# Four dense runs of edge groups, counts as bytes, rows loaded straight for float32r

### What is the reference?

```python
agg = segment_sum(x[src], dst);  h = agg + x                       # layer 0, over the edges
h1 = relu(batchnorm(h @ W1 + b1));  u = relu(h1 @ W2 + b2)         # hidden width 1024
x = layernorm(x + u)
norm = dinv[src] * dinv[dst]                                       # dinv = 1/sqrt(degree + 1)
for W, b in three layers:                                          # layers 1 to 3
    h = relu(segment_sum((h @ W.T)[src] * norm, dst) + b)
return layernorm(x + h)
```

### Which lines change?

`DENSE` gets four runs, of 15, 15, 15 and 7 groups, 52 of the 104, so 52 groups are sparse in layers 1 to 3. Lengths, tile counts and block counts become lists by run (DG, DT, NSG = 8, 8, 8, 4); there are 416 tiles in 28 blocks, each with 3 or 4 groups of layer 0, and 196 steps a layer, of which the 49 of the last run have counts of 4 blocks. `ENDS` becomes 9, 23, 37, 44. With the same rule as before, STEPS_AT gives 3 or 4 steps to a group (4 or 5 in the first ten of layer 1) and 7 half steps to each of groups 38 to 44.

The counts (`ablk`, `ad_d`, `abuf`) are uint8 in place of bfloat16. The rows are no longer cast: `hbuf` is declared float32r, loaded through a float32 view, and read by the matmuls; `taken` is gone, TensorE waits for the load itself, and a part of `hbuf` is loaded again after the step that read it (`s_step`). load_rows is issued behind the step k and no longer behind step k + 2. Steps 0 and 1 are widened during the MLP stage. In layer 0 the degree counts and a copy of `place` (`placeb`, made by ScalarE ahead of the strips) are bfloat16. TB (one-hot buffers) goes from 4 to 6.

The diff, cut to its core:

```diff
-DENSE = ((0, 15), (36, 51), (72, 87))
+DENSE = ((0, 15), (29, 44), (58, 73), (84, 91))
...
-    ENDS = [15, 33, NSP - 8]
+    ENDS = [9, 23, 37, NSP - 8]
...
-            k = 2 + (d * NSG + g) * 4
+        for g in range(NSG[d]):
+            k, e = (2 + n * (NG - 3) // NS for n in (S0[d] + g, S0[d] + g + 1))
...
-            LATE_AT[k] += range(t0, t0 + 4)
-            EARLY_AT[k + 1] += range(t0 + 4, t0 + 6)
-            LATE_AT[k + 1] += range(t0 + 6, t0 + 8)
-            EARLY_AT[k + 2] += range(t0 + 8, t0 + 10)
-            LATE_AT[k + 2] += range(t0 + 10, t0 + 12)
-            EARLY_AT[k + 3] += range(t0 + 12, t1)
+            at = t0
+            for here, n in ((LATE_AT[k], 5), (EARLY_AT[k + 1], 3), (LATE_AT[k + 1], 3)) if e - k == 3 else (
+                    (LATE_AT[k], 4), (EARLY_AT[k + 1], 2), (LATE_AT[k + 1], 2), (EARLY_AT[k + 2], 2), (LATE_AT[k + 2], 2)):
+                here += range(at, min(at + n, t1 - 1))
+                at = min(at + n, t1 - 1)
+            EARLY_AT[e - 1] += range(at, t1)
...
-    ad_d = nc.dram_tensor("ad_d", (ND, P, NSG, NB * P), BF16).ap()
+    ad_d = nc.dram_tensor("ad_d", (ND, P, MSG, NB * P), U8).ap()
...
-        TB = 4
+        TB = 6
...
-        ablk = part(vreg, NBP * P // 2).bitcast(BF16).rearrange("p (b n) -> p b n", n=P)
+        ablk = part(vreg, NBP * P // 4).bitcast(U8).rearrange("p (b n) -> p b n", n=P)
...
-        hbuf = sb("hbuf", [P, BLOCKS, HALVED * D])
-        taken = sb("taken", [P, 2, HALVED * D], F32R)
+        hbuf = sb("hbuf", [P, BLOCKS, HALVED * D], F32R)
...
             def keep_strips(a, i):
                 g = aggs[a]
+                wait(act, g["sum"], i - 1)
+                if a == 0:
+                    act.wait_ge(g["hot"], i + 1)
+                    act.copy(placeb[:, i % 2, :, :], place[:, i % 2, :, :])
                 act.wait_ge(g["strip"], i + 1)
-                wait(act, g["sum"], i - 1)
...
             def load_rows(n, e, stored_by):
-                wait(act, s_wide, (n - 1) * BLOCKS + l1)
+                wait(act, s_step, (n - 1) * BLOCKS + l1)
...
             def widen(k):
-                if bl in (0, FRONT):
-                    act.wait_ge(s_rl[bl // FRONT], (n + 1) * 16)
                 wait(act, s_step, k - 1)
-                act.copy(wide[:, k % 2, :, :], abuf[n % 2][:, :, bl * P:(bl + 1) * P])
-                act.copy(taken[:, k % 2, :], hbuf[:, bl, :]).then_inc(s_wide, 1)
+                ns = NSG[k // NB % ND]
+                act.copy(wide[:, k % 2, 0:ns, :], abuf[n % 2][:, 0:ns, bl * P:(bl + 1) * P]).then_inc(s_wide, 1)
...
             def feed(k, stored_by):
-                k += 2
                 n, bl = k // BLOCKS, k % BLOCKS
-                if k < 3 * STEP:
-                    widen(k)
-                    if bl in (FRONT - 1, BLOCKS - 1) and n + 1 < 3 * ND * DLOADS:
-                        load_rows(n + 1, bl // FRONT, stored_by)
+                if k + 2 < 3 * STEP:
+                    widen(k + 2)
+                if bl in (FRONT - 1, BLOCKS - 1) and n + 1 < 3 * ND * DLOADS:
+                    load_rows(n + 1, bl // FRONT, stored_by)
...
+                if r == MLOAD + 4:
+                    widen(0)
+                    widen(1)
...
             def dense_step(a, d, b):
+                n, bl = k // BLOCKS, k % BLOCKS
+                if bl in (0, FRONT):
+                    pe.wait_ge(s_rl[bl // FRONT], (n + 1) * 16)
                 pe.wait_ge(s_wide, k + 1)
...
-                        for q in range(2):
-                            n1 = min(4 * q + 4, NSG)
+                        for q in range(-(-NSG[d] // 4)):
+                            n1 = min(4 * q + 4, NSG[d])
-                                            taken[:, k % 2, e * D + h * P:e * D + (h + 1) * P],
+                                            hbuf[:, bl, e * D + h * P:e * D + (h + 1) * P],
```

More of the change, by code:

```diff
@@ L10 @@
 I32 = mybir.dt.int32
+U8 = mybir.dt.uint8
 U32 = mybir.dt.uint32
@@ L61, in gnn_kernel @@
     ND = len(DENSE)
-    DG = DENSE[0][1] - DENSE[0][0]
-    DT = DG * TILES
-    NSG = -(-DT // SUPER)
+    DG = [g1 - g0 for g0, g1 in DENSE]
+    DT = [n * TILES for n in DG]
+    NSG = [-(-n // SUPER) for n in DT]
+    G0, T0, S0 = ([sum(n[:d]) for d in range(ND + 1)] for n in (DG, DT, NSG))
+    NT, NS, MSG = T0[ND], S0[ND], max(NSG)
     STEP = ND * NB
-    assert all(g1 - g0 == DG and g1 < NG for g0, g1 in DENSE) and 4 < NSG <= 8
+    assert all(g1 < NG for g0, g1 in DENSE) and 4 < NSG[0] and MSG <= 8
     SPARSE = [k for k in range(NG) if not any(g0 <= k < g1 for g0, g1 in DENSE)]
@@ L202, in gnn_kernel @@
         strips = sb("strips", [P, 2, HALVES * D])
-        counts = sb("counts", [P, 2, HALVES])
+        counts = sb("counts", [P, 2, HALVES], BF16)
+        placeb = sb("placeb", [P, 2, HALVES, WIN], BF16)
         shift = sb("shift", [P, NG, HALVES])
@@ L527, in store_block @@
                 sp.wait_ge(s_ba, LAST[g] + 1)
-                sp.dma_start(ad_d[g // NSG, :, g % NSG, :],
+                d = max(d for d in range(ND) if S0[d] <= g)
+                sp.dma_start(ad_d[d, :, g - S0[d], :],
                              ablk[:, 0:NB, :].rearrange("p b n -> p (b n)")).then_inc(s_bst, 16)
@@ L798, in _ @@
                     act.wait_ge(s_degl, 32)
[L799 removed]
+                    act.wait_ge(s_bst, 16 * NS)
                     load_block(0)
@@ L820, in _ @@
                         k = step_of(*step)
-                        ahead = ((k + 2) // BLOCKS + 1) // (ND * DLOADS) + 1 > a
+                        ahead = (k // BLOCKS + 1) // (ND * DLOADS) + 1 > a
                         feed(k, (s, ORDER1, STORES[a]) if ahead else (rows, order, STORES[a - 1]))
@@ L918, in group_sums @@
                         ins = pe.matmul(ps[0:1, 5, DH * WIN:DH * WIN + WIN], counts[:, i % 2, u:u + 1],
-                                        place[:, i % 2, u, :], start=(u == 0), stop=(u == HALVES - 1))
+                                        placeb[:, i % 2, u, :], start=(u == 0), stop=(u == HALVES - 1))
                 ins.then_inc(g["sum"], 1)
@@ L1169, in tile_rows @@
                 dve.tensor_tensor(over, rowt[:, P:P + NG], least[:, 1, :], ALU.subtract)
-                top, low, gap = (t.rearrange("p (d t) -> p d t", d=ND) for t in (tops, lows, past))
-                step(dve.tensor_tensor(gap[:, :, 0:DT - 1], top[:, :, 0:DT - 1], low[:, :, 1:DT], ALU.subtract))
+                step(dve.tensor_tensor(past[:, 0:NT - 1], tops[:, 0:NT - 1], lows[:, 1:NT], ALU.subtract))
                 dve.tensor_scalar(offs[:, :], off, 0.0, float(P - SPAN), ALU.max, ALU.min)
-                for n, t in enumerate((off, wide, less, gap[:, :, 0:DT - 1], span, under, over)):
-                    ins = dve.tensor_reduce(worst[:, n:n + 1], t, mybir.AxisListType.XY if n == 3 else AX_X, ALU.max)
+                for n, t in enumerate((off, wide, less, past[:, 0:NT - 1], span, under, over)):
+                    ins = dve.tensor_reduce(worst[:, n:n + 1], t, AX_X, ALU.max)
                 step(ins)
@@ L1408, in _ @@
             for a in range(1, 4):
-                s, r, done = fast[a], 0, (a - 1) * ND * NSG
+                s, r, done = fast[a], 0, (a - 1) * NS
                 make_hot(a, 0, SPARSE[0])
@@ L1429, in _ @@
                                               ALU.add).then_inc(s_dacc, 1)
-                        done += NSG
+                        done += NSG[d]
                         dve.wait_ge(s_dacc, done)
```

65 lines of the change are left out of this document (31 added, 34 removed).

### What did one profiled run look like?

How to read it: one execution, slowest core, us unless ns; L and a number is a source line. 1 busy time by engine, 2 the same in 40 slices (tenths; PEclk the granted TensorE clock), 3 DMA queues, 4 the chain that set the end, 5 groups by cost and what they waited for, 6 DMA issues and landing times.

```text
span 3186.5 us, 46357 instructions
## 1 busy us (share of the span) xinstructions
PE 2396.0 (75%) x15792; PEld 1752.1 (55%) x15792; DVE 1331.7 (42%) x3395; ACT 1286.8 (40%) x2083; POOL 2216.7 (70%) x2323
## 2 busy tenths in 40 slices
PE   3666667666666679878888877778798777888985
PEld 2444444443444467756666655556575555666663
DVE  6666666666566356611313132122141412322414
ACT  0333333333333245544455534445454344454440
POOL 6777777777777700177777775777777767777775
PEclk9888888888888789998999989889998988898987
DMA  4455554454555459877878877778787777777864
GB/s 135 160 175 173 173 174 159 152 173 154 174 173 175 149 197 348 297 252 255 311 275 300 292 260 237 243 249 319 268 308 271 247 247 248 255 277 253 299 215 133
DMA packets 338457, 729.62 MB, mean 229 GB/s; under 512 B 45859, under 2 KB 181497, under 8 KB 329243
## 3 DMA queue, kind: packets, MB, share of 16 engines
q0 software_dynamic: 111216, 318.91, 31.2%
q10 hardware_dynamic: 124112, 231.65, 20.6%
q1 hardware_dynamic: 102875, 175.86, 15.6%
HBM read 592.65 MB, written 133.57 MB: 228 GB/s over the span
## 4 chain that ended last, share of the span: by engine, by line
PE 54%; issue 14%; DVE 14%; DMA 8%; ACT 4%; DVEq 3%; ACTq 1%; POOL 0%; SPq 0%
PE ps L1044 24%; PE ps L914 8%; PE ps L896 7%; PE ps L952 5%; PE ps L962 4%; DVE vreg L1228 4%; DMA hbuf<-parts_d 3%; PE ps L1031 2%; DMA xs<-in_x_dram 2%; DVE vreg L1216 2%; PE ps L926 2%; DMA xs<-x_d 2%; PE ps L918 1%; DVEq L1222 1%; DMA ad_d<-vreg 1%
## 5 line engine op out<-in xcount | busy, mean ns | idle before, releaser
L606 POOL DMA_INDIRECT ring<-table_d,idx x1416 | 1355.0, 957 | 497.1 <-issue 429.8
L606 POOL DMA_INDIRECT ring<-in_x_dram,idx x832 | 845.9, 1017 | 260.7 <-issue 251.9
L1044 PE MATMUL ps<-wide,taken 128*128 128x512 f32 x3528 | 967.6, 425 | 16.7 <-issue 12.3
L1044 PEld LDWEIGHTS ps<-wide,taken 128*128 128x128 f32 x3528 | 687.0, 203 | 240.8 <-issue 87.8
L769 ACT CAST wide<-abuf 128x1024 fp32r<-128x1024 bf16 x441 | 461.5, 1047 | 527.3 <-PE ps L1044 468.7
L896 PE MATMUL ps<-ring,hot 128*32 128x256 f32 x4496 | 359.4, 443 | 368.9 <-issue 327.7
L1189 DVE TENSOR_TENSOR acc<-acc,ps 128x256 f32 x281 | 116.5, 415 | 986.8 <-PE ps L914 985.0
L896 PEld LDWEIGHTS ps<-ring,hot 128*32 128x32 f32 x4496 | 140.1, 121 | 513.0 <-issue 440.8
L914 PE MATMUL ps<-place,strips 128*128 128x128 f32 x2248 | 352.9, 307 | 91.5 <-ACT strips L650 64.7
L914 PEld LDWEIGHTS ps<-place,strips 128*128 128x128 f32 x2248 | 329.8, 219 | 139.4 <-ACT strips L650 90.9
L726 ACT CAST vreg<-ps 128x600 bf16<-128x600 f32 x360 | 224.6, 664 | 329.1 <-PE ps L926 196.9
(11 more groups left out here) (128 smaller groups left out, 1766.3 us busy)
## 6 DMA issues: line engine op xcount, KB each, us to landing
abuf<-ad_d ACTq DMA_DIRECT2D x63, 1792.0 KB, 9.3
hbuf<-parts_d ACTq DMA_DIRECT2D x63, 1024.0 KB
hbuf<-parts_d ACTq DMA_DIRECT2D x63, 768.0 KB
ad_d<-vreg SPq DMA_DIRECT2D x24, 1568.0 KB, 6.4
parts_d<-vreg SPq DMA_DIRECT2D x72, 512.0 KB, 5.3
h_d<-ureg SPq DMA_DIRECT2D x23, 1024.0 KB, 10.0
ureg<-h_d POOLq DMA_DIRECT2D x23, 1024.0 KB, 8.3
ring<-table_d,idx POOLq DMA_INDIRECT x1416
```

The lines of the kernel that those rows point to most:

```text
L606: pool.indirect_dma_start(out=ring[:, i % SLOTS, j, :], out_offset=None, in_=table[0:N, :], in_offset=at).then_inc(g["rows"][i % SLOTS], 16)
L1044: ins = pe.matmul(ps[:, 2 + 4 * q + h, 0:(n1 - 4 * q) * P].rearrange("p (s n) -> p s n", n=P), taken[:, k % 2, e * D + h * P:e * D + (h + ...
```

### How long did it take before?

| | |
|---|---|
| three runs | 3200.41, 3195.92, 3193.79 us; median 3195.92 |
| the profiled execution | 3188.35 us, its span 3186.5 us (first to last instruction) |
| busy share of the span | TensorE 75%, VectorE 42%, ScalarE 40%, GpSimd 70% |
| mean granted TensorE clock | 0.884 of full |
| DMA | 729.6 MB, mean 229 GB/s |
| first stage (layer 0) | gathers from 11.6 to 1110 us |
| layers 1 to 3 | gathers from 1341 to 3160 us |

### Faster or slower?

The edit saved 5.0% of the run time.

| | before | after |
|---|---|---|
| median of 8 runs each | 3194.86 us (3187.81 to 3201.19) | 3034.88 us (3028.31 to 3042.96) |
| ratio | | 0.9498, 95% interval 0.9483 to 0.9514 |
| profiled execution, its span | 3188.35, 3186.5 us | 3031.97, 3029.9 us |

The forecast was 3036 us. A smaller part of it is luck too: the profiled execution was forecast at 3028 us and took 3032, and the median lies 2.9 us above it, where the forecast added 7.6.

The account below looks back on a forecast made before the run. GpSimd's back-to-back gathers were taken to bound the kernel. Profiled 3188.4 us - 211 + 3 x 10 for the layers + (10 + 3 + 8) for the first stage = 3028; with 7.6 to the median, 3036 us, range 2975 to 3135.

Parts of the forecast that it names:

- GpSimd sets the pace: Layers: gathers stay back to back at 10.06 us a group, 523 us a layer against TensorE's 504.
- 211 us removed: Layers: seven sparse groups fewer in each, 70.4 us of gathering a layer, 211 us over three.
- 30 us given back by the layers: Layers: TensorE's lateness costs 10 us a layer, three times, bounds 0 and 50 a layer.
- The lateness of the fourth run: Run of half steps: TensorE leaves it up to 18 us late, some 7 more from the runs before.
- the limit of the ring, 25 us: Gather ring of four groups: GpSimd stops only when TensorE is beyond 25 us late.
- Waits for dense rows, 0 to 7 us a run and the fourth worse: TensorE on hbuf loads: 0 to 1 us a load in runs one to three, longest in the half steps.
- The rival of row loads: Layers: every first part about 2 us late, 37 us a layer, 3117 us in all; chance 20%.
- The second cast counted at nothing: ScalarE's row cast (L770, 271 us) goes; it lay beside TensorE, which waited 4.5 us for it: 0.
- The first stage, 21 us: First stage: 10 us given back, 3 us more setup, 8 us for longer gathers.
- Byte adds at 0.72: First stage, VectorE: every add into byte counts takes 0.72 us instead of 0.577, 50 us over 360 tiles.
- VectorE's slack: First stage: 102 us more VectorE work set against 118.4 us in which TensorE waits for gathered rows.
- the first rival: Layers: give-back stays near nothing, 0 to 20 us, as the ring swallows the fourth run; some 2995 us; chance 15%.

Follow-up runs that it names:

- three runs: Changed kernel with the three old dense runs (15, 15, 15) and their ends, bytes, direct rows and bf16 degree counts kept: 3227.07 us, ratio 1.0082 to the kernel before.

### Why the prediction came out, and where it missed

**GpSimd sets the pace: right.** Its gathers stay 0.30 us apart in all layers, but for 1.8 us of stops in layer 3: 524.1 us for 52 groups in layer 1, 10.08 a group. The sum had TensorE 19 us short of it a layer; halving the gathers shows 15 to 20.

**211 us removed: right** (211.5 with the same cuts).

**30 us given back by the layers: half of it.** Measured 4.4 in the table waits and 10.1 behind the last gather. The lateness of the fourth run was sized well, 18 us and 7 from the runs before: the lag grew by 21.1, 15.6 and 18.5 us to 25.5, 21.1 and 30.2. So was the limit of the ring, 25 us: at 25.5 GpSimd was not stopped, at 29 to 30 it was, 0.51 and 1.32 us. The term missed was the end of it. The last seven groups gave back 17 and 16 us of the 20 in layers 1 and 2, which leaves almost nothing, but only 9 in layer 3: there each light group carries the serial chain shown above, 10.6 us long, and can't catch up on a gather pace of 10.06.

**Waits for dense rows, 0 to 7 us a run and the fourth worse: right in place, high in size.** 27.5 us in 22 waits over all three layers, the longest 3.58 us in the half steps. The rival of row loads, 2 us for every first part, would have 84 x 2 = 168. The transfer is just fast enough: with twice the bytes of counts there are 78.1 us of it and the time is 29 us worse.

**The second cast counted at nothing: true of the kernel before only.** With three runs its removal brings nothing that shows; with four, putting it back, with the old place of the loads, costs some 33 us. The prediction looked for the cover of the cast in the rows of the old kernel, where 147 full steps hid it, and did not ask what hides it in 49 half steps, which need the same 256 KB of rows and the same cast for half of the products. Since the change takes it away, the forecast was not hurt. The step would have failed in a forecast of four runs alone.

**The first stage, 21 us: measured 40.9, the one real miss.** It was 3 for setup (0.3), 10 for a chain that overtakes GpSimd (2.6 us of stops; it was 1.2) and 8 for longer gathers: 40.1. The step that failed is "if this grows with the tiles, 50 x 56 / 360 = 8 us". Tiles alone, in bf16, gave 864.6 - 845.9 = 19 us, and the byte adds 886.0 - 864.6 = 21 more (26 at three runs, up to 30 on one chip). The term was scaled by the number of tiles, where the time counts in which VectorE is at adds and one-hots, and this grew, by the earlier trace rows, by 56 x (0.577 + 0.662) = 69 us and, with bytes, by 90 more (416 x 0.217).

I had taken from the Trainium skill's "SBUF — State Buffer", section "Who interferes with whom", that byte adds, having no two-port mode, add nothing. By rows they cost 21 to 30 us, and all adds 62. The same section has a VectorE instruction with two SBUF inputs contend with a GpSimd instruction that reads SBUF, and a gather does read its row numbers from `idx`; the trace agrees with that half. It infers that generating a transfer's descriptors is not touched by such an add; here the measurement differs, and decides. Which port or lock it is, no run shows.

**Byte adds at 0.72: 0.796.** This is above the upper bound of 0.577 + 0.14 as well; the bound came from the longest add seen in bf16, which bounded nothing about bytes. No byte add is of a short kind, as the prediction took it: the shortest of the 416 takes 0.76 us, where the 360 bf16 adds before go from 0.44 to 0.78. Clear 1.392 against 1.36, and its waits for the store 1.4 us against 18.3: right.

**VectorE's slack: right size, wrong row.** The 102 us of more work (VectorE is busy 108 us longer) were set against 118.4 us in which TensorE waits for rows. This wait hardly changed (114.5). What shrank is VectorE's own waiting, first for the product of the degree counts, then for the MLP's first product. From 80 us to the end of the first stage's gathers, before and then after:

```profile
DVE ureg L1187 <- PE ps L918: 145.9, 57, 13.2
DVE ureg L1241 <- PE ps L952: 74.2, 80, 3.0
```

```profile
DVE ureg L1196 <- PE ps L928: 80.6, 33, 10.5
DVE ureg L1250 <- PE ps L962: 66.7, 78, 3.7
```

220.1 less 147.3 is 73 us. Not all of it need be slack that was used up: the product of the degree counts is itself shorter in bf16 (32.3 us of TensorE, 74.5 before), and no run separates the two.

In the layers it was the first rival that came out: it had 0 to 20 us given back, measured are 14.5. (Its point of 2990 and 7.6 make 2998, not 2995.) What put the time at the forecast all the same is the first stage, 20 us dearer than summed. Of the fourth run's 187 us some 29 hang on the bytes and 33 on the direct rows, each undone alone; how the two together would go was not tried.

### What carries over to other kernels?

Where GpSimd issues gathers back to back, VectorE work laid beside them can be paid in part even with no wait anywhere, here 0.16 to 0.3 us for each microsecond of adds from SBUF and of one-hots, and nothing for clears and for adds from PSUM: look at the length of the gathers, not at their waits. A cover must be looked for in the new schedule: a step that halves its products keeps its loads and its casts whole. And lateness that the next stage swallows in the middle of a kernel is paid in full at its end.

### What did the runs show of the hardware?

The indirect gather of 128 rows is 0.946 us undisturbed, 0.949 in three of the kernels. What goes with a longer one is the VectorE instruction that is running when the gather begins. All 832 gathers in the first stage of the changed kernel, by that instruction:

| running as the gather begins | gathers | mean, us | over 0.96 us |
|---|---|---|---|
| nothing | 271 | 0.945 | 1 |
| a clear (memset) | 45 | 0.945 | 0 |
| an instruction with an operand in PSUM | 144 | 0.950 | 6 |
| a one-hot of a tile (L1218, L1219) | 140 | 1.153 | 74 |
| a byte add (L1237) | 170 | 1.232 | 133 |
| `hot` or `place`, float32, two operands in SBUF (L1203, L1205) | 49 | 1.342 | 45 |
| others | 13 | 1.073 | 6 |

In 118 of the 271 in the first row a byte add begins while the gather runs, and their mean is 0.946 us as well. GpSimd and then VectorE in order of time:

```profile
366.14 0.95 POOL L615 DMA_INDIRECT ring<-in_x_dram,idx  x1 [0.30 <-issue]
367.39 0.94 POOL L615 DMA_INDIRECT ring<-in_x_dram,idx  x1 [0.30 <-issue]
368.64 1.49 POOL L615 DMA_INDIRECT ring<-in_x_dram,idx  x1 [0.30 <-issue]
```

```profile
365.33 1.39 DVE L1225 MEMSET vreg<- 128x1600 uint32 x1 [0.28 <-issue]
367.55 0.78 DVE L1237 TENSOR_TENSOR vreg<-vreg 128x600 bf16 x1 [0.82 <-DVE vreg L1225]
368.52 0.80 DVE L1237 TENSOR_TENSOR vreg<-vreg 128x600 bf16 x1 [0.19 <-DVE vreg L1237]
```

The first gather begins beside a clear, an add begins while the second one runs, and neither is longer. The third begins 0.12 us into an add that has 0.68 us to go, and takes 0.54 us more. The three kinds that lengthen hold 97 of the 99 us that the 832 gathers take above 0.946 each, the byte adds 48.6 of them. With counts in bf16 the adds hold 18.6 us over the same 416 tiles, and before, over 360, they held 17.2. So the bytes' cost is a longer add: 170 gathers begin beside one at 1.232 us in the mean, where 160 did beside bf16 adds at 1.062. These times look as if the gather waited for that instruction to end; what it would wait for, no run shows.

The casts on ScalarE take the same time from bytes as from bf16 (1.047 and 1.048 us for 1024), but an in-place add on VectorE takes 0.796 us where its bf16 form takes 0.579.
